# The dequantisation of x in one GpSimd multiply, a new order of ScalarE's work, and two x tiles loaded early

### Which function is being tuned?

```python
def quant_dequant_act_1x128(x):            # blocks of 128 features of one row
    amax = jnp.max(jnp.abs(xb), axis=-1, keepdims=True)
    safe = jnp.maximum(amax, 1e-4)
    q = (xb * (448.0 / safe)).astype(jnp.float8_e4m3fn)
    return (q.astype(jnp.float32) * (safe / 448.0)).reshape(E, M, K)
...
xq = quant_dequant_act_1x128(_layernorm(x))
wq = quant_dequant_weight_128x128(ctx_2048)   # the same, in blocks of 128 x 128
x = x + jnp.tanh(g_xattn[0]) * jnp.einsum('emk,enk->emn', xq, wq)
x = x + jnp.tanh(g_ffn[0]) * _L0_ffn_ref(_layernorm(x), ...)
```

### What was edited?

ACT's five blocks of the dequantisation of x and their semaphore are gone, and POOL multiplies all eight blocks in one instruction. On ACT, a step's context magnitude and w_hi pieces come right behind a_hi, the w_lo pieces are split in two halves around the magnitude of x, and the normalisation is followed by the output base alone. PE's transpositions stand at other places among the 48 matmuls. The loads of x tiles 0 and 1 are issued right behind the first seven context loads.

```diff
@@ sync @@
                 load_ctx_ahead(RESIDENT)
+                for t in range(2):
+                    load_x(t)
...
-                    if is_tile(r + 3):
-                        t = r + 3
...
+                    if is_tile(r + 3) and r + 3 >= 2:
+                        load_x(r + 3)
@@ gpsimd @@
                         pool.wait_ge(S["x_rounded"], r + 3)
-                        pool.tensor_tensor(blocks(xq[i][:, :])[:, ON_ACT:, :], blocks(xq[i][:, :])[:, ON_ACT:, :], spread(x_scale[i][:, :])[:, ON_ACT:, :], ALU.mult).then_inc(S["x_dequant_pool"], 1)
+                        pool.tensor_tensor(blocks(xq[i][:, :]), blocks(xq[i][:, :]), spread(x_scale[i][:, :]), ALU.mult).then_inc(S["x_dequant"], 1)
@@ scalar @@
                         act.activation(a_hi[i].rearrange("p k c -> p (k c)"), ps_t[:, :], ACT.Copy).then_inc(S["a_hi_ready"], 1)
+                    if is_tile(r + 9):
+                        c = r + 9
+                        act.wait_ge(S["c_units"], c + 1)
+                        if c:
+                            act.wait_ge(S["c_rounded"], c)
+                        if upto(r + 2):
+                            act.wait_ge(S["x_rounded"], upto(r + 2))
+                        act.activation(mag[:, :], c_slot(c)[:, :], ACT.Abs, scale=ROUND).then_inc(S["c_magnitude"], 1)
                     if is_tile(r + 8):
-                        lay(r + 8, c_slo, w_lo, "w_lo_ready")
+                        lay(r + 8, c_shi, w_hi, "w_hi_ready")
...
                     tally(ranked_in(r)[:1])
+                    if is_tile(r + 8):
+                        lay(r + 8, c_slo, w_lo, "w_lo_ready", end=KB // 2)
...
                         act.activation(mag[:, :], xq[i][:, :], ACT.Abs, scale=ROUND).then_inc(S["x_magnitude"], 1)
+                    if is_tile(r + 8):
+                        lay(r + 8, c_slo, w_lo, "w_lo_ready", first=KB // 2)
...
-                    if is_tile(r + 2):
-                        i = (r + 2) % 2
-                        act.wait_ge(S["x_rounded"], r + 3)
-                        for k in range(ON_ACT):
-                            last = act.activation(xq[i][:, k * P:(k + 1) * P], xq[i][:, k * P:(k + 1) * P], ACT.Copy, scale=x_scale[i][:, k:k + 1])
-                        last.then_inc(S["x_dequant_act"], 1)
...
-                    if is_tile(r + 9) and r >= FIRST_X:
-                        lay(r + 9, c_shi, w_hi, "w_hi_ready")
-                    if is_tile(r + 10):
-                        c = r + 10
...
-                        act.activation(mag[:, :], c_slot(c)[:, :], ACT.Abs, scale=ROUND).then_inc(S["c_magnitude"], 1)
-                    if is_tile(r + 9) and r < FIRST_X:
-                        lay(r + 9, c_shi, w_hi, "w_hi_ready")
@@ tensor @@
-                        pe.wait_ge(S["x_dequant_act"], t + 1)
-                        pe.wait_ge(S["x_dequant_pool"], t + 1)
+                        pe.wait_ge(S["x_dequant"], t + 1)
...
-                                if n == 12:
-                                    turn_ctx(r)
                                 if n == 14:
                                     spread_scores(r, 0)
-                                if n == 28:
+                                if n == 20:
+                                    turn_ctx(r)
+                                if n == 30:
                                     turn_x(r)
```

More of the change, by code:

```diff
@@ L135, in gated_cross_attention @@
         names = """ident_zero ident_f ident_b consts_set gates_in gates wr_in
-            x_bn x_stats x_neg_mean x_ve x_rstd x_nmr x_norm x_amaxed x_scaled x_inverse x_units x_magnitude x_magic x_rounded x_dequant_act x_dequant_pool x_turned
+            x_bn x_stats x_neg_mean x_ve x_rstd x_nmr x_norm x_amaxed x_scaled x_inverse x_units x_magnitude x_magic x_rounded x_dequant x_turned
             a_hi_ready a_lo_ready products x1_ready x1_mean x1_squares x1_var x1_rstd x1_gated x1_out_scale x1_out_bias
@@ L148, in gated_cross_attention @@
         FIRST_X = -3
-        ON_ACT = 5
         def c_slot(c):
@@ L203, in load_ctx_ahead, with load_x @@
                     sp.dma_start(c_ahead[:, :], ctx_rows[c * P:(c + 1) * P, :]).then_inc(S["c_ahead_in"], 16)
+                def load_x(t):
+                    if t >= XR:
+                        sp.wait_ge(S["x1_ready"], t - XR + 1)
+                    elif t >= 2:
+                        sp.wait_ge(S["c_rounded"], t + 3)
+                    sp.dma_start(x_ring[t % XR][:, :], x_rows[t * P:(t + 1) * P, :]).then_inc(x_in[t % XR], 16)
                 for c in range(RESIDENT):
@@ L428, in keep_row, with lay @@
                         act.activation(score_rows[b][:, h * T // 2:(h + 1) * T // 2], ps_row[:, :], ACT.Copy).then_inc(S["row_copied"], 1)
-                def lay(c, scale, out, ready):
+                def lay(c, scale, out, ready, first=0, end=KB):
                     w = c // NT
@@ L436, in lay @@
                         act.wait_ge(S["products"], (w - 1) * NT)
-                    for k in range(KB):
+                    for k in range(first, end):
                         last = act.activation(out[w % 2][:, k, (c % NT) * P:(c % NT + 1) * P], ps_c[:, k * P:(k + 1) * P], ACT.Copy, scale=of_tile(scale, c)[:, k:k + 1])
-                    last.then_inc(S[ready], 1)
+                    if end == KB:
+                        last.then_inc(S[ready], 1)
                 for r in range(FIRST, LAST_STEP + 1):
```

### What did one profiled run look like?

The page is one execution under the profiler, slowest core; times in us unless marked ns, Lnnn a source line. Parts: engine busy times, 40 slices in busy tenths (PEclk is TensorE's granted clock), DMA queues, the critical chain, the costliest instruction groups (busy, mean ns, idle before and its releaser), DMA issues. The chain is left out here.

```text
span 1529.1 us, 19411 instructions
## 1 busy us (share of the span) xinstructions
PE 1353.5 (89%) x6486; PEld 1100.3 (72%) x6487; DVE 959.9 (63%) x1410; ACT 727.4 (48%) x1402; POOL 638.2 (42%) x436
## 2 busy tenths in 40 slices
PE   1299999999898638999999899999999999999997
PEld 0187777677777426777777778888888888888886
DVE  7889888887777667777777714445655165246412
ACT  5788888888767643444433432333322122122210
POOL 3356566566444332222222234343434343434342
PEclk9999999999999859999999999999999999999999
DMA  4656766665333232221111144333343433343331
GB/s 170 228 184 215 235 232 208 221 224 196 123 133 111 112 109 72 66 56 56 55 55 55 27 159 117 83 83 104 89 108 85 108 84 110 82 110 82 110 82 55
DMA packets 179711, 183.28 MB, mean 120 GB/s; under 512 B 6040, under 2 KB 153536, under 8 KB 179648
## 3 DMA queue, kind: packets, MB, share of 16 engines
q1 hardware_dynamic: 177344, 174.11, 36.7%
q0 software_dynamic: 2304, 8.39, 1.5%
HBM read 146.82 MB, written 35.65 MB: 119 GB/s over the span
## 5 line engine op out<-in xcount | busy, mean ns | idle before, releaser
L633 POOL TENSOR_TENSOR w_rest<-w_staged,w_top 128x2048 fp32r<-128x2048 f32 x72 | 331.9, 4609 | 578.8 <-ACT w_top L629 578.8
L629 ACT ACTIVATE w_top<-w_staged 128x2048 fp32r<-128x2048 f32 x72 | 137.7, 1913 | 232.8 <-PE ps_d L1533 124.0
L597 PE MATMUL ps_o<-w_hi,a_hi 128*128 128x512 f32 x512 | 206.0, 402 | 16.2 <-issue 16.2
L597 PE MATMUL ps_o<-w_lo,a_hi 128*128 128x512 f32 x512 | 204.5, 399 | 0.0
L597 PE MATMUL ps_o<-w_hi,a_lo 128*128 128x512 f32 x512 | 203.1, 397 | 0.0
L1506 DVE TENSOR_TENSOR o_lo<-act_t,o_hi 128x512 f32 x32 | 142.7, 4460 | 36.2 <-ACT o_hi L1450 36.2
L597 PEld LDWEIGHTS ps_o<-w_hi,a_hi 128*128 128x128 f32 x512 | 97.2, 190 | 43.8 <-issue 24.9
L597 PEld LDWEIGHTS ps_o<-w_hi,a_lo 128*128 128x128 f32 x512 | 97.3, 190 | 20.6
L1193 PE MATMUL ps_proj<-h_hi,w_top 128*128 128x512 f32 x256 | 105.7, 413 | 6.5 <-DVE w_rot L1115 5.8
L597 PEld LDWEIGHTS ps_o<-w_lo,a_hi 128*128 128x128 f32 x512 | 97.4, 190 | 18.0
L1513 DVE TENSOR_TENSOR x_t<-x_t,ps_d 128x512 f32 x32 | 22.0, 686 | 133.3 <-PE ps_d L1533 133.3
(11 more groups left out here) (288 smaller groups left out, 3085.8 us busy)
## 6 DMA issues: line engine op xcount, KB each, us to landing
x_ahead<-in_x_dram SPq DMA_DIRECT2D x32, 512.0 KB, 3.2
x_ring<-in_x_dram SPq DMA_DIRECT2D x32, 512.0 KB, 5.5
hidden_dram<-x SPq DMA_DIRECT2D x32, 512.0 KB, 4.1
out_dram<-x SPq DMA_DIRECT2D x32, 512.0 KB, 3.8
w_staged<-in_L_ffn_w_gate_dram SPq DMA_DIRECT2D x32, 512.0 KB, 4.2
w_staged<-in_L_ffn_w_up_dram SPq DMA_DIRECT2D x32, 512.0 KB, 5.5
w_staged<-in_L_ffn_w_down_dram SPq DMA_DIRECT2D x32, 512.0 KB, 4.5
c_ahead<-in_ctx_dram SPq DMA_DIRECT2D x26, 512.0 KB, 5.7
```

The source lines that it names most:

```text
L597: last = pe.matmul(ps_o[i][:, cols], left[i][:, k, :], right[w][:, k, cols], start=n % (3 * KB) == 0, stop=n % (3 * KB) == 3 * KB - 1)
L629: act.activation(self.hi[slot][:, :, :], self.staged[slot][:, :, :], ACT.Copy).then_inc(self.hi_ready, 1)
L633: pool.tensor_tensor(self.lo[slot][:, :, :], self.staged[slot][:, :, :], self.hi[slot][:, :, :].bitcast(F32), ALU.subtract).then_inc(self. ...
```

### How fast was the old version?

| | before |
|---|---|
| time, median of 3 runs | 1536.84 us (1530.94 to 1537.69) |
| time of the profiled execution | 1530.78 us |
| its span | 1529.1 us |
| busy PE / DVE / ACT / POOL, share of the span | 89% / 63% / 48% / 42% |
| 200 to 300 us: PE, DVE, ACT, POOL busy | 92.3, 89.5, 85.7, 61.7 us |
| granted TensorE clock, 200 to 300 us | 1.00 |

### Faster or slower?

Change in run time: -1.2%.

The changed kernel takes 1515.51 us (median of 4 runs, 1514.96 to 1517.07), the kernel before 1535.62 us (4 runs, 1530.94 to 1537.69). The ratio is 0.9875, with a 95% interval of 0.985 to 0.99: 20.1 us faster by the medians. The span of the profiled execution is 1513.8 us against 1529.1 us, 15.3 us less. The profiled execution of before was one of its fastest, so the two traces show 15.3 of the 20.1 us.

The account below looks back on a forecast made before the run. First stage bound by a ring of waits (PE for dequantisation, DVE for a_hi), no engine full. 25 us over 23 steps, 3.97 us of ramp and about 1 us at the end: 1536.8 - 29 = 1508 us, 1495 to 1528 in 8 of 10.

Parts of the forecast that it names:

- a ring: First stage, each step: PE waits 0.46 us for ACT's dequantisation, then DVE 1.6 us for a_hi; no engine is full.
- The queue ahead of a_hi: On ACT, output base, eight w_hi pieces and a magnitude between transposition and a_hi: some 4 us, removed by the order.
- The ordinary step: First-stage step making one tile of 128 rows: from 14.0 to 12.9 us, 1.1 less.
- DVE's own work: DVE's share of a first-stage step without its wait for a_hi: 14.0 - 1.6 = 12.4 us.
- PE's own need: PE's time in a first-stage step without its waits: about 12.6 us.
- Waits of DVE for squares and magnitude: In the new ring the square comes one magnitude later behind a_hi, giving back about 0.3 us.
- Taking 1.6 us a step off ACT: ACT's five dequantisation pieces removed, 1.6 us a step; POOL's multiply grows from 0.82 to about 1.9 us.
- Steps of 12.9 us for all context tiles: Some 23 first-stage steps with context work, each 1.1 us shorter: 25 us in all.
- The last eight steps: The last eight steps of the first stage: about 1 us gained.
- The ramp: At the start, early x loads remove ACT's wait of 3.97 us.
- The way to the other side: POOL's longer multiply stretches DVE's two-input passes; at 1.6 us each step about 1548 us; slower by over 0.5%: 0.05.

### Why was the prediction right, and where it missed?

The main cause of the 20 us is the new order of the work, above all ScalarE's. Before, once PE had transposed a tile of x, ACT still had the output base, eight w_hi pieces and a context magnitude to do, so a_hi started 2.84 us after its input was there, and DVE stood waiting for a_hi 22.5 us in 14 steps. In the changed kernel a_hi starts 0.04 us after the transposition. With the new order, and ACT's five blocks of the dequantisation left on ACT, the kernel took 1502.0 us, 32 us less than before; without the early loads 1506.8 us. Putting the whole dequantisation on POOL on top of that costs 12 to 13.5 us. So the change gained by its order and lost by its other half. The order is ACT's and PE's in one: that ACT's part makes the gain is read from the vanished queue, as no run has one without the other.

- **What bounds the stage.** The prediction named a ring, with DVE waiting for a_hi and PE for the dequantisation. Right: DVE's wait for a_hi went from 22.5 to 0.1 us in 200 us, and the ordinary step from 13.99 to 12.89 us. The queue ahead of a_hi was put at some 4 us; it was 2.84.
- **The ordinary step, forecast 12.9 us.** It came out at 12.89, in part by luck. DVE's own work was taken as 12.4 us, and a kernel in which POOL multiplied only three blocks of x ran at 12.36. PE's own need was taken as 12.6 us, which is too much, as PE kept up with that step of 12.36. Waits of DVE for squares and magnitude were put at about 0.3 us: the trace has 0.34 us for the magnitude. From DVE's work these terms give 12.7 us and not 12.9. The missing 0.2 us was not foreseen: it is x_scale, held up by POOL's context multiply.
- **Taking 1.6 us a step off ACT, counted as a gain.** The forecast took the freed ACT time and the queue as one gain. In the new order, ACT's five pieces cost only 8.7 us in all (1502.0 with them, 1493.3 with the five blocks left unscaled), where ACT without them stands idle 23.6 us in 200 us waiting for the transposition; POOL's longer multiply costs 21 to 22 us (1515.5 against 1493.3). With the old order the whole multiply on POOL gained 0.45%, 1527.9 us, and ACT's freed time became a wait of its context magnitude for POOL.
- **Steps of 12.9 us for all context tiles, 25 us over 23 steps.** This term was too large. Six of the 21 steps from tile 2 to 23 took 14.2 to 14.6 us, and the stretch 279.9 us, 9.0 us over 21 times 12.9; before, it was 1.7 us over 21 times 14.0. Left out of the sum was work that comes only every fourth or eighth step. In four of the six, the row statistics that POOL makes push back its next multiply, and with it ACT's square and DVE's passes. In the other two a small DVE product of 128 x 8 elements took 1.57 us instead of 0.50, and ended 0.03 us after POOL's multiply beside it:

```profile
199.20 1.57 DVE L414 TENSOR_TENSOR scores<-scores,token_facts 128x8 f32<-128x8 f32 x1
...
198.85 1.89 POOL L302 TENSOR_TENSOR shared_row<-shared_row,c_inv 128x1024 f32<-128x1024 f32 x1
```

Before, DVE's 1.54 us of waiting a step took up most of such work (1.01 us of it were left in the long steps, of 14.39 us); in the new order there is no such wait. With POOL multiplying three blocks only, the longest step is still 13.62 us against an ordinary one of 12.36 and the stretch 7.3 us over 21 ordinary steps, so most of the 9.0 us belongs to the order and not to the longer multiply. What the statistics alone cost wasn't separated: placed ahead of the dequantisation they made the longest step 16.40 us and the time 1522.4.

- **The last eight steps, forecast 1 us shorter in all.** They came out 3.2 us longer (112.4 against 109.2 us). Here no context work fills the engines, and a step is one chain from rounding over dequantisation and transposition to a_hi. In it POOL's 1.90 us stand in for ACT's 1.57: 12.29 against 11.92 us in the step to tile 29. With five blocks put back on ACT it is 11.93, and the eight steps take 108.0 us, so the order alone gave the 1 us that was forecast, and the longer multiply takes about that much back, 0.37 us in a step without a lower clock such as this one. The other part is TensorE's clock. After waits of PE of about 2.5 us the changed kernel has two stretches of some 3 us at a granted clock of 0.50 (1.2 GHz), one from 427 us, one from 471 us; before, the clock was 1.00 (2.4 GHz) from 400 to 500 us. The first of them, in the view by stretches (start and end, length, busy time of PE, PEld, DVE, ACT and POOL, granted clock, DMA share, GB/s):

```profile
426.00:430.00 4.00, 2.67 (x11) 2.48 (x12) 2.65 (x5) 0.08 (x1) 3.32 (x3) 0.63 0.44 178
```

Such a stretch made one step 1.6 us longer in two pairs of kernels with the same work in that step (18.00 against 16.43 us, and 17.05 against 15.49). By that, an estimate, the clock accounts for about 3 of the 3.2 us.

- **The ramp, forecast 4 us.** Right: 3.6 us at the first a_lo and 3.9 at tile 2. The new order with the old loads took 4.8 to 6.3 us more than with the early ones. Alone, in the old order, the early loads made no difference that can be measured (ratio 0.9997).
- **The way to the other side.** POOL's multiply would slide under DVE's passes and stretch them, at 1.6 us in each step. The mechanism was right and its size far too large: among the steps with products a context pass took about 2.05 us instead of 1.22 four times, and x_scale 0.50 us on average over 32 tiles instead of 0.18. That is some 13 us of DVE's time in all, an estimate (32 x 0.32 us and 4 x 0.83 us), where 1.6 us in each of 32 steps would be 51.

The sum had 29 us, where its terms of 25, 4 and 1 give 30, and the medians gave 20.1. About 7 us (9.0 - 1.7) were lost in the long steps and 4 us in the last eight (1 us less forecast, 3.2 us more measured). The two traces have 15.3 of the 20.1 us, and show one loss more: the first two of the 23 steps gained 0.3 us together, where 1.1 each was counted. The time, 1515.5 us, stayed within the range of 1495 to 1528.

That DVE is held up by POOL's multiply and not merely slow is read from the ends. In the changed kernel, x_scale started at 134.26 and ended at 134.64, POOL's multiply at 134.61; in the kernel with the statistics moved, 272.65 and 272.62. In the five kernels where POOL's dequantisation takes 0.83 us, the one before among them, none of the 32 x_scale took more than 0.30 us; in the changed kernel and in the one with the old order and the whole multiply on POOL the longest took 1.37. The Trainium skill, SBUF — State Buffer, section Who interferes with whom, says that VectorE and GpSimd share a pair of ports, that a VectorE instruction with two SBUF inputs contends for it with a GpSimd instruction that reads SBUF, that tensor_scalar can contend in its two-port mode, and that "Whoever issues first gets the shared pair for the whole instruction". By that rule, the trace agrees: the context pass reads two SBUF tiles, and it ended 1.08 us after POOL's multiply, a little under the 1.22 us that it takes alone.

### What carries over to other kernels?

Before work is moved from a busy engine to an idle one, look at what stands between the wait that ends last and the instruction that ends it: here moving w_hi and a magnitude behind a_hi gave 32 us together with new places of PE's transpositions and two early loads, and moving 1.6 us a step of work from ACT to POOL then cost 12 to 13.5. Price the receiving engine by the chain it stands in and by whom it holds up, not by its busy share: POOL was 62% busy from 200 to 300 us before and 76% after, and 1.07 us more of it in each step cost 21 to 22 us, some 3 of them (an estimate) by way of TensorE's clock. When a step's slack is taken away, count also the work that comes every fourth or eighth step; most of it had been hidden in that slack.

### What did the runs show of the hardware?

- A tiny instruction can be held up until a large one on another engine ends. DVE's x_scale, 8 elements in a row, took 0.17 us or up to 1.37 us; in one ordinary step it took 0.38 us, in another kernel 1.12 us, and both times it ended 0.03 us after POOL's multiply of 1.90 us.
- It goes the other way as well. POOL's mean, one element in each row, took 1.18 us beside DVE's context pass and ended 0.05 us after it, and 0.19 us in an ordinary step.
- DVE's passes with one operand in PSUM were not held up: the pass that makes x1 from ps_o took 1.25 us and a_lo 1.22 us, also where a POOL multiply ran beside them from 134.96 to 136.86 us (they started at 134.79 and 135.97).
- TensorE's granted clock fell to 0.50 (1.2 GHz) for about 3 us after a wait of PE of about 2.5 us, and that step took 1.6 us longer. It doesn't follow every such wait: one of 2.55 us in the kernel before went by with the clock at 1.00.
